# Output projection: the order of ScalarE's copies and statistics, tile by tile

## The edit

ScalarE's program alone is reordered. Before, `act_ln` of tile tt (the two small activations for 1/std and the normalization of the residual buffer) stood ahead of `act_x1T` of tile tt-1 (the copy of the transposed rows). Now the copy of tile tt-1 stands ahead of `act_ln` of tile tt. Instructions and their number stay as they are, and so do the other engines' programs.

```diff
         act_ln(s, 0)
-        for tt in range(1, 8):
+        act_ln(s, 1)
+        act_x1T(s, 0)
+        act_x1T(s, 1)
+        for tt in range(2, 8):
             act_ln(s, tt)
-            act_x1T(s, tt - 1)
-        act_x1T(s, 7)
+            act_x1T(s, tt)
         s.wait_ge(sem.pe_lg, 8)
```

## The computation

```python
q, k, v = proj(Wq, bq), proj(Wk, bk), proj(Wv, bv)
q, k = rotary(q), rotary(k)
attn = softmax(einsum('bhqd,bhkd->bhqk', q, k) * scale)
out = einsum('bhqk,bhkd->bhqd', attn, v)
x = layernorm(x + einsum('bsd,ed->bse', out, Wo) + bo)
w = sigmoid(x @ Wg.T)                        # 8 experts, the top 2 are kept
g = silu(x @ W1[e].T) * (x @ W3[e].T) * w[e]
x = layernorm(x + sum over the 2 experts of g @ W2[e].T)
```

## Where the time went without the edit

| | before |
|---|---|
| median of 3 runs | 1885.78 us (1873.04 to 1973.76) |
| profiled execution | 1870.46 us, span 1868.5 us on its slowest core |
| spans of the 8 cores | 1849.5 to 1868.5 us |
| PE / DVE / ACT / POOL busy | 82% / 41% / 33% / 20% of the span |
| chain that ended last | DMA 59%, PE 27%, issue 5% |

### One profiled run, no edit

One profiled execution on the slowest core, in us unless ns is written; L12 is line 12 of the kernel. 1 busy time (PEld: TensorE's weight loads), 2 busy tenths in 40 slices (PEclk: granted clock), 3 DMA queues, 4 the chain that ended last, 5 costly groups with the idle time before them and its releaser, 6 DMA issues.

```text
span 1868.5 us, 25564 instructions; the slowest of 8 cores (1849.5 to 1868.5 us)
## 1 busy us (share of the span) xinstructions
PE 1531.6 (82%) x8313; PEld 800.1 (43%) x8477; DVE 772.2 (41%) x1158; ACT 618.5 (33%) x998; POOL 371.1 (20%) x375
## 2 busy tenths in 40 slices
PE   3799999999999989999757567186998799789970
PEld 0455555555555554555313233032443344334430
DVE  0176766777766666766503332410111011101104
ACT  0145555555555544555721111101111111011114
POOL 2000100001000010000104120133443244234420
PEclk9999999999999999999978788588999899889995
DMA  9979999999999999999997961997799967998349
GB/s 148 175 90 118 121 113 117 125 117 123 111 115 125 117 123 110 117 116 116 124 161 201 222 161 66 170 178 137 183 252 284 301 113 231 307 251 264 57 71 357
DMA packets 76062, 298.31 MB, mean 160 GB/s; under 512 B 20640, under 2 KB 20768, under 8 KB 65952
## 3 DMA queue, kind: packets, MB, share of 16 engines
q0 software_dynamic: 68592, 254.49, 82.7%
q1 hardware_dynamic: 7344, 42.18, 6.3%
HBM read 607.09 MB, written 121.63 MB: 390 GB/s over the span
## 4 chain that ended last, share of the span: by engine, by line
DMA 59%; PE 27%; issue 5%; another core or an unknown queue 4%; DVE 2%; POOL 1%; ACT 1%; ACTq 0%; SPq 0%; DVEq 0%; POOLq 0%
DMA we_bf<-we_t 43%; PE pb L281 25%; DMA y_rows<-ost,sidx 7%; DMA wo_sb<-wo_t 3%; DMA w_a<-we_bf,widx 2%; DMA w_b<-we_bf,widx 1%; DMA fy<-y_rows 1%; PE pb L521 1%; DMA xg<-x_rows,gidx 1%; DMA ybuf<-x_rows 1%; PE pb L483 0%; ACT x1T L1098 0%; POOL w_a L1195 0%; DVE ybuf L711 0%
## 5 line engine op out<-in xcount | busy, mean ns | idle before, releaser
L1063 ACT ACTIVATE ex<-pb,mq_sb 128x512 bf16<-128x512 f32 x512 | 323.9, 684 | 272.4 <-PE pb L281 239.2
L681 DVE TENSOR_TENSOR acc<-acc,ex 128x1024 f32<-128x1024 f32 x210 | 256.1, 1220 | 130.0 <-ACT ex L1063 127.5
L281 PE MATMUL pb<-xT,wk_sb 128*128 128x512 bf16 x1008 | 258.3, 386 | 1.1 <-issue 0.2
L281 PE MATMUL pb<-wv_sb,xT 128*128 128x256 bf16 x2048 | 250.5, 273 | 1.6 <-ACT ex L1032 0.7
L281 PEld LDWEIGHTS pb<-wv_sb,xT 128*128 128x128 bf16 x2048 | 199.5, 98 | 51.5 <-issue 2.0
L1171 POOL DMA_DIRECT2D we_bf<-we_t x72 | 49.5, 687 | 751.7 <-DMA we_bf<-we_t 751.5
L281 PE MATMUL pb<-w_a,xgT 128*128 128x512 bf16 x751 | 172.9, 386 | 6.8 <-DMA w_a<-we_bf,widx 4.8
L1161 ACT ACTIVATE ost<-pb,gate 128x512 f32<-128x512 f32 x92 | 62.7, 687 | 349.3 <-PE pb L281 251.1
L281 PE MATMUL pb<-xT,wq_sb 128*128 128x512 bf16 x495 | 131.0, 390 | 54.1 <-DMA xT<-x_t 40.9
L281 PE MATMUL pb<-w_b,xgT 128*128 128x512 bf16 x688 | 156.5, 382 | 18.7 <-DMA w_b<-we_bf,widx 17.7
L281 PE MATMUL pb<-ex,vbuf 128*128 128x512 bf16 x483 | 150.0, 382 | 13.9 <-DVE aoT L697 12.3
(11 more groups left out here) (168 smaller groups left out, 1509.3 us busy)
## 6 DMA issues: line engine op xcount, KB each, us to landing
we_bf<-we_t POOLq DMA_DIRECT2D x72, 1024.0 KB, 19.3
w_a<-we_t POOLq DMA_DIRECT2D x6, 2048.0 KB, 26.5
w_b<-we_t POOLq DMA_DIRECT2D x6, 2048.0 KB, 39.3
wq_sb<-wq_t POOLq DMA_DIRECT2D x16, 512.0 KB, 20.9
wk_sb<-wk_t POOLq DMA_DIRECT2D x16, 512.0 KB, 24.6
xT<-x_t POOLq DMA_DIRECT2D x16, 512.0 KB, 15.9
wv_sb<-wv_t POOLq DMA_DIRECT2D x8, 1024.0 KB, 23.6
wo_sb<-wo_t POOLq DMA_DIRECT2D x8, 1024.0 KB, 49.3
```

The lines of the kernel that those rows point to most:

```text
L281: return t.matmul(o, lhsT, rhs, start=first, stop=last, skip_group_check=True)
L681: v.tensor_tensor(acc.ap(), acc.ap(), ex[n % 4].ap(), ALU.add).then_inc(sem.dve_acc, 1)
L1063: s.activation(A(ex[n % 4], qb * 512, 512), bank(qb), AF.Exp, bias=mq_sb.ap()[:, h % 2:h % 2 + 1], scale=SCALE).then_inc(sem.act_exp, 1)
```

## Expected

TensorE was taken to bound the projection, stopping once in each tile. From 1880 us, about 55 for waits and some 8 for clock, less 5 for residuals and 10 for backlog, gave 48 us: 1832 us, range 1812 to 1860.

## Measured

The kernel now needs 2.6% less time.

| | before | after |
|---|---|---|
| median of 10 runs | 1872.46 us | 1823.21 us (1820.25 to 1829.62) |
| ratio, with 95% interval | | 0.9738 [0.9714, 0.9762] |
| profiled execution | 1870.46 us | 1823.35 us, span 1821.4 us on its slowest core |
| PE / DVE / ACT busy | 82% / 41% / 33% | 84% / 43% / 34% |

The kernel is 2.6% faster, 49 us by the medians. Executions in which some of the cores ran at a lower granted clock take longer and are left out of every ratio here, but not of the medians.

A forecast was written before the change was run, and what follows sets the result against it.

The forecast's parts named there:

- six of the eight waits: TensorE's waits in the projection for ScalarE's copy into x1T, tiles 1 to 6: claimed to go, about 55 us.
- The clock: Projection: the half of matmuls after each wait runs 1.4 us longer at a lower granted clock; six times, some 8 us.
- The residuals' reload chain: Projection, tiles 4 to 7: residuals come by a serial chain of store, reload and bias; 5 us taken back.
- the wait for tile 6's logits: End of the projection: counted among the six waits, tiles 1 to 6, that go, about 55 us together.
- The backlog of weight loads: Gather and first expert weights: loads issued at the projection's end fall closer behind the one before; up to 10 us lost.
- The feared slower time of 1925 us: Bunched expert weight loads hold up the first expert steps by more than the projection gains; slower by over 2%: 0.04.
- 63 - 5 - 10: Whole kernel: 63 us at most from waits and clock, less 5 for residuals and 10 for backlog: 48 us.
- The start of 1880 us: Whole kernel before the change: time the forecast started from, between the profiled run and the median.

## Afterwards

### Why the prediction was right

**The main cause: TensorE no longer waits for a copy that ScalarE had queued behind other work.** The prediction said that six of the eight waits, 55 us, would go. They fell from 54.7 us to 1.6 (means of 8 cores), 53.1 us. With ScalarE's old order kept and TensorE's logits moved one half later instead, 17.8 us of the wait were left and the kernel was as fast (ratio 0.9748 against 0.9738); with half of the waits put back, half of the projection's gain was left (29.6 us of 57.9). The gain therefore belongs to the wait, and not to ScalarE's order as such.

**The clock: right in kind, some 3 us too small.** The prediction took 1.4 us per wait from one half, six times, 8 us in all, for the half that runs at a lower granted clock behind each wait. That half was one of the quickest. On the six cores whose records show each of them in one piece, the halves behind a wait took 8.3 to 9.9 us against 7.07, 2.2 us more in the mean, and only five follow a wait, for the sixth wait comes behind the last half: 11.0 us. With the waits of the kernel before filled with useless matmuls, so that only the clock changed, the projection was 10.8 us shorter. Behind a wait the weight loads of the first matmuls started 0.43 us apart, the 1.2 GHz level for 512 columns; at a granted clock of 1.00 a half of 32 matmuls went from 1049.43 to 1056.33 us, 0.216 us each, the 2.4 GHz level. The Trainium skill, "TensorE: Matmul & The Clock Gate", section "Wait — 56ns, not 53.3ns?", gives 426.7 and 215.7 ns from start to start at 512 columns for the two levels; this trace agrees.

**The residuals' reload chain: the step that failed.** The prediction took 5 us back because stores, reloads and bias adds of the residuals would be late for tiles that now take 16 us (15.1 measured). They cost TensorE nothing: on core 4 the bias add of tile 6 ended 2.4 us before VectorE's first add of that tile, and on core 6, the only core on which VectorE waited for a residual from tile 4 on (4.67 us), TensorE ran on. With the old order for the last three waits 29.6 us of the gain were left and 28.3 gone, so the late tiles gained as much as the early ones. About the same sum, 6.9 us (none before), was taken back by another wait, which the prediction did not have: the transposes waiting for normalized rows. Of this, 5.3 us lie at the end. The prediction counted the wait for tile 6's logits among those that go whole, but behind it tile 7's transposes have no further half to hide their own statistics behind; the logits of tile 6 used to wait there for the same work. The other 1.6 us (a mean; 2.0 to 3.6 us on five cores) came where GpSimd's bias add fell on VectorE's write of the rows. That the two sums are alike is luck.

**The sum of the projection.** 53.1 + 10.8 - 6.9 is 57.0 us; measured were 57.9.

**The backlog of weight loads: right, with its upper bound.** The prediction allowed up to 10 us for loads bunched ahead of the gather; the stretch behind the last logits grew by 10.0 us (684.1 to 694.1). Of this, 7.9 us lie ahead of the first expert step, which began 47.2 us behind the last logits instead of 39.3; the wait for the first gathered rows grew from 16.5 to 24.5 us. Before, one load was issued 61.5 us ahead of the three that the projection's end releases, and landed in a stage in which the DMA engines were 42% busy; now it is 15.6 us ahead on the page's core. The cores of the changed kernel bear this out: the one with the longest distance, 16.1 us, waited 22.6 us for the rows, the one with the shortest, 9.5 us, waited 28.95. A part of it has a cause that the prediction did not name: the end of the last half, which releases the three loads, now lies 9.2 us ahead of the last logits instead of 12.4, since the wait of 8.65 us between them has given way to the 5.3. The gather is issued 22.9 us behind the last logits in both kernels, so the loads have some 3 us less to land in. By these times some 3 of the 8.0 us come from that and the rest from the bunching, which is an estimate. Putting the gather ahead of one load only moved the wait to the weights (the first expert step still began 47.6 us behind the last logits, against 47.2), while taking away seven eighths of that load started it 9.5 us earlier and shortened the rest by 14.5 us. So it is the amount of data ahead of the first step, and not the order, that sets its start. The 2 us that the stretch lost behind that start are not traced to a cause. The feared slower time of 1925 us would have needed several times the whole.

**The total.** 63 - 5 - 10 gave 48 us. The two profiles differ by 48.0 us from the first logits to the end, the medians by 49.25. So close a sum is in part luck: the waits gave 2 us less and the clock 3 us more than forecast, and the 6.9 us for the transposes stand where the 5 for the residuals were. The start of 1880 us was set some 7 us above the later median of 1872.46, which is most of the difference between 1832 and the 1823.21 measured.

### What to carry to other kernels

When an engine waits each tile for a short instruction of another engine whose input has long been ready, look at what stands ahead of that instruction in the other engine's program: here a 1 us copy behind a tile's statistics cost 8.65 us six times, and either engine's order could be changed to mend it. Price such a wait with the matmuls behind it, which ran at the lower clock (10.8 us on top of 53.1 here). Then ask which transfers landed during the wait: when a stage ends 58 us earlier, the loads that its end releases come 58 us earlier too, closer behind those already under way, and the last 11.7 us of this projection's gain bought nothing, since a kernel without them ended at the same time.

### What the runs showed that was not expected

VectorE's write of the normalized rows takes 1.35 us, but 5.19 us when GpSimd's bias add is under way (timeline of the kernel after, the page's core; the first line is the write alone):

```profile
1053.14 1.35 DVE L730 TENSOR_SCALAR x1b<-ybuf,mv 128x2048 bf16<-128x2048 f32 x1 [0.93 <-ACT mv L1088]
...
1067.85 4.50 POOL L1344 TENSOR_TENSOR ybuf<-ybuf,bo_b 128x2048 f32<-128x2048 f32 x1 [16.01 <-DMA ybuf<-x_rows]
1068.25 5.19 DVE L730 TENSOR_SCALAR x1b<-ybuf,mv 128x2048 bf16<-128x2048 f32 x1 [0.93 <-ACT mv L1088]
...
1073.80 1.05 PE L483 MATMUL pb<-id_bf,x1b 128*128 128x128 bf16 x16 [2.19 <-DVE x1b L730]
```

It ended 1.09 us after the GpSimd instruction that had started 0.40 us ahead of it, and the transposes waited 2.19 us for it. Where the write began later within a bias add it took less, but ended as far behind it: 2.18 us long and 1.09 us behind on core 4, 2.71 and 1.08 on core 6. VectorE's add of the residual and its statistics, under way within the bias add from 1047.32 us, took 1.29 and 1.27 us as elsewhere: the two engines do not slow each other in every pair of instructions. The Trainium skill, "SBUF — State Buffer", section "SBUF: two separate sides", says that VectorE and GpSimd share one pair of ports, and that an instruction of GpSimd and one of VectorE that needs the pair (in a two-port mode, or with two inputs in SBUF beside a GpSimd instruction that reads SBUF) exclude each other: whichever starts first holds it for its whole instruction. The rows agree with this; no run here shows in which mode the write runs, and none tried the collision by itself.
